# Where the blocks of value matmuls stand inside a portion of an attention kernel

**Trace summary.** One profiled execution on the slowest core, in us unless ns is written; L12 is line 12 of the kernel. 1 busy time (PEld: TensorE's weight loads), 2 busy tenths in 40 slices (PEclk: granted clock), 3 DMA queues, 4 the chain that ended last, 5 costly groups with the idle time before them and its releaser, 6 DMA issues.

```text
span 794.2 us, 16148 instructions
## 1 busy us (share of the span) xinstructions
PE 724.3 (91%) x6240; PEld 477.7 (60%) x6240; DVE 535.6 (67%) x654; ACT 439.6 (55%) x798; POOL 489.1 (62%) x188
## 2 busy tenths in 40 slices
PE   3998989898898899899889899898999999999998
PEld 2886655444444444444444444443478988998897
DVE  4677886787777777778778777778026564456443
ACT  2664425667667667666667766767932333224312
POOL 2530799999999999999999998000026433143300
PEclk9999985999999999999999999999999999999999
DMA  7999985426516515625724733600064224422300
GB/s 228 322 336 373 357 255 67 67 58 120 83 50 113 107 41 98 108 48 90 122 44 81 121 53 72 120 30 29 35 188 128 94 78 135 129 67 80 126 26 26
DMA packets 69712, 93.42 MB, mean 118 GB/s; under 512 B 24288, under 2 KB 47120, under 8 KB 69648
## 3 DMA queue, kind: packets, MB, share of 16 engines
q1 hardware_dynamic: 66480, 89.41, 45.2%
q10 hardware_dynamic: 3168, 3.15, 1.4%
HBM read 53.90 MB, written 38.01 MB: 116 GB/s over the span
## 4 chain that ended last, share of the span: by engine, by line
PE 76%; ACT 8%; DVE 7%; DMA 5%; issue 2%; SPq 1%; POOL 0%; DVEq 0%; ACTq 0%; POOLq 0%
PE ps L522 30%; PE ps L709 18%; PE ps L616 16%; ACT ering L867 7%; PE ps L627 6%; PE ps L602 5%; DVE mx L986 5%; DMA qk_parts<-parts 2%; DMA xin<-in_L_attn_x 1%; DMA w_raw<-in_L_attn_Wo 1%; SPq L406 1%; PE ps L695 0%; DVE parts L938 0%; PE ps L533 0%; DVE xn L928 0%
## 5 line engine op out<-in xcount | busy, mean ns | idle before, releaser
L986 DVE TENSOR_REDUCE mx<-ps 128x2 f32<-128x1024 f32 (+2 forms) x320 | 350.6, 1116 | 99.3 <-PE ps L602 54.4
L867 ACT ACTIVATE ering<-ps 128x512 f32<-128x512 f32 x576 | 307.0, 614 | 143.9 <-PE ps L602 110.8
L616 PE MATMUL ps<-kst,qst 48*128 48x512 f32 (+3 forms) x768 | 234.8, 409 | 47.2 <-ACT ering L867 29.6
L1143 POOL TENSOR_SCALAR lut_tmp<-idx,lut_b 128x1408 f32<-128x1408 int32 (+1 forms) x45 | 232.5, 5167 | 4.6
L616 PEld LDWEIGHTS ps<-kst,qst 48*128 48x128 f32 x768 | 113.3, 189 | 185.9 <-DVE mx L986 68.6
L627 PE MATMUL ps<-qst,kst 50*128 50x512 f32 (+3 forms) x768 | 222.5, 394 | 0.8 <-ACT ering L867 0.8
L709 PE MATMUL ps<-ering,vg 128*32 128x512 f32 (+3 forms) x1536 | 163.5, 514 | 1.0 <-ACT ctx_sb L873 0.5
L1145 POOL TENSOR_TENSOR wf<-wf,lut_tmp 128x1408 f32<-128x1408 f32 (+1 forms) x45 | 147.7, 3283 | 3.8
L627 PEld LDWEIGHTS ps<-qst,kst 50*128 50x128 f32 x768 | 113.1, 190 | 9.5 <-ACT ering L867 7.4
L885 ACT ACTIVATE gated<-ps 128x512 f32<-128x512 f32 (+1 forms) x48 | 28.6, 596 | 116.7 <-PE ps L522 116.7
L1041 DVE TENSOR_TENSOR hid<-ps,gated 128x512 f32<-128x512 f32 x40 | 27.7, 692 | 81.1 <-ACT gated L885 80.9
(11 more groups left out here) (84 smaller groups left out, 946.9 us busy)
## 6 DMA issues: line engine op xcount, KB each, us to landing
qk_parts<-parts SPq DMA_DIRECT2D x32, 512.0 KB, 7.9
qst<-qk_parts SPq DMA_DIRECT2D x96, 128.0 KB, 4.3
kst<-qk_parts SPq DMA_DIRECT2D x96, 128.0 KB, 6.7
context<-ctx_sb SPq DMA_DIRECT2D x16, 512.0 KB, 6.4
xn_turned<-xt SPq DMA_DIRECT2D x8, 512.0 KB, 8.3
v_rows<-v_sb SPq DMA_DIRECT2D x8, 512.0 KB, 6.9
vg<-v_rows SPq DMA_DIRECT2D x32, 128.0 KB, 6.0
xt<-xn_turned SPq DMA_DIRECT2D x8, 512.0 KB, 3.4
```

The lines of the kernel that those rows point to most:

```text
L616: return nc.tensor.matmul(ps_m[i % MBANKS][:, p, o * w:(o + 1) * w], qst[r][rows, heads[o] // PAIR, qb * P:(qb + 1) * P], kst[r][rows, hea ...
L867: nc.scalar.activation(ering[:, u % ERING], unit_bank(r, g, u), ACT.Exp, scale=SCALE).then_inc(exp_done, 1)
L986: nc.vector.tensor_reduce(dst, ps_m[i % MBANKS][:, :, 0:n * w].rearrange("p e (h k) -> p e h k", k=w), AX.X, ALU.max).then_inc(reduced, 1)
L1143: then(nc.gpsimd.tensor_scalar(dst, idx[:, c0:c1], float(v), lut_b[:, v:v + 1], ALU.is_equal, ALU.mult))
```

**Timings so far.**

| what | before |
|---|---|
| time, median of 3 runs | 794.22 us (793.99 to 801.0) |
| the profiled execution: its time, its span | 795.94 us, 794.2 us |
| TensorE busy | 724.3 us (91%) |
| VectorE busy | 535.6 us (67%) |
| ScalarE busy | 439.6 us (55%) |
| idle time of TensorE before the maximum matmuls (L616) | 47.2 us, 29.6 of it ended by L867 on ScalarE |
| mean granted clock of TensorE | 0.985 |

**Computes.**

```python
xn = _layernorm(x, axis=-1)
x = x + attn(xn, Wq, Wk, Wv, Wo, bo) + ffn(xn, lut, gate_idx, up_idx, down_idx)

# attn
q = (x @ Wq).reshape(b, s, H, DH)
k = (x @ Wk).reshape(b, s, H, DH)
v = (x @ Wv).reshape(b, s, H, DH)
scores = jnp.einsum('bqhd,bkhd->bhqk', q, k)
causal = jnp.tril(jnp.ones((s, s), dtype=bool))
scores = jnp.where(causal, scores, -jnp.inf)
attn = jax.nn.softmax(scores / np.sqrt(DH).astype(np.float32), axis=-1)
ctx = jnp.einsum('bhqk,bkhd->bqhd', attn, v).reshape(b, s, D_OUT)
return ctx @ Wo + bo

# ffn: w = lut[idx] for each of the three weights
h = jax.nn.silu(gate) * up
return _ghost_linear(h, down_idx, lut)
```

**Change tried.** In a portion that has a score, the blocks of values that followed on the portion's masks are issued between its first and its second pair of matmuls. Portion 15, without a score, keeps its block behind it. What a block computes and what it waits for stay the same.

```diff
@@ group_steps
         maxed += max_time[i]
+        blocks = [(ahead_v, v) for ahead_v, at in ((-1, b + NMP), (0, b)) for v in range(NV) if VALUE_BEAT[v] == at]
+        if paired:
+            steps[-1] += (blocks,)
         if (ahead, i) == (2, 1):
             assert 2 * s == TURN_UNIT, s
             steps.append(("turn", 1))
-        for ahead_v, at in ((-1, b + NMP), (0, b)):
-            steps += [("values", ahead_v, v) for v in range(NV) if VALUE_BEAT[v] == at]
+        if not paired:
+            steps += [("values", *block) for block in blocks]
@@ context_out_before
         if kind == "beat" and which[1] is not None:
             done = 2 * which[1] + 2
-        elif kind == "values" and which[0] in HALVES:
-            at[ahead] = done
+            blocks = which[2]
+        else:
+            blocks = [(ahead, which[0])] if kind == "values" else []
+        for ahead_v, v in blocks:
+            if v in HALVES:
+                at[ahead_v] = done
@@ beat
-            def beat(first, second):
+            def beat(first, second, blocks=()):
...
                             if o == ns - 1 and not diags:
                                 mm.then_inc(s_done, 1)
+                    if k == 0:
+                        for block in blocks:
+                            values(*block)
                 if masks:
@@ group
-                        i, s = which
+                        i, s, *blocks = which
                         first = (*of, i) if ahead <= left else None
-                        beat(first, None if s is None else (t, r, g, PAIR * s))
+                        blocks = [(t + (r + a) // RING3, (r + a) % RING3, g + a, v) for a, v in (blocks[0] if blocks else ())
+                                  if a >= -begun]
+                        beat(first, None if s is None else (t, r, g, PAIR * s), blocks)
```

**Effect.** Slower: a run takes 7.0% more time than it did.

The kernel with the blocks in the middle takes 858.43 us (median of 4 runs, 847.09 to 873.64) against 794.87 us: slower by a ratio of 1.070 (95% interval 1.065 to 1.075). Its runs differ among each other by the clock that TensorE was granted, 0.963, 0.953, 0.937 and 0.915 on average over the span, and the ratio is that of the first two (847.09 and 854.05 us); the run that was profiled is the last, with 873.64 us and a span of 871.8 us.

A forecast was written before the change was run, and what follows sets the result against it. TensorE was taken to set the pace in attention. ScalarE's waits cancel at some 1.9 us a group, VectorE's add 0.6 to 0.8 us over some 15 groups, 9 to 12 us on 794.87: 803 us, range 790 to 813.

The forecast's parts named there:

- No work is removed, TensorE sets the pace with gaps: Attention stage: TensorE sets the pace, waiting some 2.5 us per 29 us group; ten blocks a group only stand elsewhere.
- ScalarE's waits are a wash: Second pairs: five exponential waits, some 1.9 us a group, disappear; about five of 0.4 us return at next portions.
- VectorE decides: Portions waiting for VectorE's 1224 ns reductions lose the cover of a block: 0.6 to 0.8 us more a group.
- the clearest place: Block at 372.95 before the portion at 374.38: without its 0.60 us some 0.83 are left against 1.3, new wait 0.45.
- Four smaller waits: At four more places in a group, new waits for VectorE's reductions of 0.1 to 0.3 us each.
- The sum, 9 to 12 us: Whole attention stage: 0.6 to 0.8 us more a group over some 15 groups gives 9 to 12 us.
- The way to a faster time that was named: Portions behind blocks find exponentials early, about 1 us a group stays won, near 782 us; chance 0.17 faster by over 1%.

The follow-up runs named there:

- run 148: Not a label: the profiled run of the changed kernel (blocks in the middle), 873.64 us, in which 148 us passed at the half clock.

**Why the prediction was wrong.**

Forecast were 803 us (790 to 813), slower by 8 us; measured were 858.43 us, slower by 63.6 us. The direction was right, the size was not, by two separate errors: the waits behind the moved blocks were put too low, and the granted clock was not in the sum.

**The main cause of the outcome** is that three of the moved blocks, those of portions 6, 9 and 13, no longer cover the waits of the portions behind them. (A portion is a first and a second pair of matmuls and then the masks on the diagonal; a block used to stand behind the masks and now stands between the pairs.) With only these three in the middle a group of four heads took 31.11 us at the full clock and the kernel 835.0 us, against 29.05 us and about 794 us with all blocks behind the masks and 31.43 us and 858.43 us with all in the middle. Shorter work on the other engines takes the loss away in part: from 2.38 us a group to 1.73 us with VectorE's reductions cut to half of their columns, and to 1.10 us with ScalarE's exponentials cut too. Some 0.3 us of the rest lie in portions where no wait is listed; that they are lost on TensorE itself, because a block now parts the two pairs, is argued only.

**No work is removed, TensorE sets the pace with gaps:** right. VectorE and ScalarE are busy in a group as long as before (22.74 against 22.55 us, 20.03 against 20.17 us). Nine blocks a group were moved, not ten: portion 15 kept its block behind it.

**ScalarE's waits are a wash** (five of about 0.4 us go at the second pairs of portions with a block, five come back at the next portion's): right in the list of waits, which has 2.0 us before and 2.1 us after in a group (the five that went were of 0.19 to 0.45 us, the five that came of 0.37 to 0.44), and wrong in time. This is the first step that failed. ScalarE has two exponentials to do behind the masks. The second pair of the next portion waits for the first of them, and the first pair of the portion after that for the second: behind the unmoved block neither was felt after portion 6, now both are. Portion 7 takes 1.50 us from its start to the start of portion 8, instead of 0.68, though the list shows only 0.44 us of it. With the reductions and the exponentials cut to half it took 1.07 us. At portions 6 to 8 the forecast gave a net of some 0.2 us (0.4 us more, 0.22 us less); it was 0.66.

**VectorE decides, 0.6 to 0.8 us a group:** the sum of its listed waits came as forecast, 0.9 us before and 1.7 us after, and the clearest place, the block of 0.60 us behind portion 13, was found: a wait of 0.45 us was forecast behind portion 14, the trace lists 0.53 us at portion 15, and from start to start portions 13 and 14 take 0.77 us more. The rest of the sum was luck. Four smaller waits of 0.1 to 0.3 us were forecast; the list has one more, of 0.51 us at portion 11, and one of 0.22 us at portion 12 is gone. The three rows of the change:

```profile
398.33 0.50 PE L623 MATMUL ps<-kst,qst 48*128 48x512 f32 x1 [0.67 <-DVE mx L998]
...
406.25 0.49 PE L623 MATMUL ps<-kst,qst 48*128 48x512 f32 x1 [0.51 <-DVE mx L998]
...
412.21 0.50 PE L623 MATMUL ps<-kst,qst 48*128 48x256 f32 x4 [0.53 <-DVE mx L998]
```

And that a block lay before the change between any two portions of which one waits for the other's reduction was misread: no block stood behind portions 4, 5, 10 and 11, and just there, at portions 6 and 12, the old order has its two waits for VectorE, of 0.71 and 0.22 us. Nor does VectorE decide: with short reductions nearly three quarters of the loss stayed.

**The sum, 9 to 12 us,** was a sum of listed waits only. From start to start a group grew by 2.38 us, three times that. Over the kernel that is about 39 us, as the old order shows with a group stretched to 31.52 us by added matmuls, which cost 40.4 us.

**The granted clock was left out of the sum**, the second error. It is at one of two levels, 1.0 or 0.5 (2.4 or 1.2 GHz); a row between them holds some of each. In the change it fell six times behind the low stretch at the start of attention; in the profiled run 148 us passed at the half clock, before 24 us. A group that lies for 20.4 us in such a stretch takes 38.1 us for 31.4. Its window, 194.5 to 214.9 us, shows what the engine does there: TensorE is busy for 20.09 of 20.40 us, and the clock is 0.50.

```profile
194.50:214.90 20.40, 20.09 (x117) 8.69 (x109) 10.34 (x11) 10.45 (x19) 19.95 (x6) 0.50 0.22 49
```

Of the 63.6 us about 39 come from the longer groups at the full clock, so about 25 are left for the clock in the median run, by the same subtraction 13 in the fastest and 40 in the slowest. The length of a group by itself does not bring the falls, since the old order kept its clock (0.982 to 0.989) with a group just as long. Five of the six falls come in portion 6, behind a run of waits of 0.37 to 0.67 us. The last wait before one of them, and the block behind it, which takes 1.72 us instead of 1.09:

```profile
193.72 0.49 PE L623 MATMUL ps<-kst,qst 48*128 48x512 f32 x1 [0.67 <-DVE mx L998]
...
194.16 1.72 PE L719 MATMUL ps<-ering,vg 128*32 128x512 f32 x8
```

With shorter waits the profiled runs of the changed order show fewer falls: with the reductions cut to half, where the wait at portion 6 is 0.18 us, two were left and neither in portion 6; with the exponentials cut too, none behind the start. In the old order with both cuts the clock fell twice, right behind waits of 1.69 and 1.00 us. But the unaltered old order has a wait of 0.71 us at portion 6 as well, and it kept its clock.

The Trainium skill, "TensorE: Matmul & The Clock Gate", section "A second HAM failure mode: psum-queue depth-cycling", tells of another kernel, in which TensorE cycles through PSUM banks and pauses shortly and often between groups of matmuls, so that its clock swings between the two levels. The trace agrees in that the levels are 0.5 and 1.0 and the waits ahead of the falls are for PSUM banks; in the 10 us ahead of a typical fall TensorE was 8.04 us busy, against 8.43 us in the same portions of the old order. But equal stretches of the change, with 8.03 to 8.05 us busy in 10, kept the full clock, and with three waits of each group filled by small matmuls (8.89 us busy), though not the two waits right before the fall, the clock still fell and the kernel took 877.8 us. What lets the clock fall, and in some groups only, stays open.

**The way to a faster time that was named,** 782 us if portions behind a block found their exponential early enough: they did not. A masked score is handed on behind the masks, and no block stands there any longer.

**What to carry to other kernels.**

Ask of a block of independent work not only which wait it will cover at its new place, but which it covered at the old one, for every consumer of the work before it: here two exponentials and one reduction. Judge a move by the time from the start of one portion to the start of the next. Here the list of waits showed 0.9 us of a loss of 2.38: a matmul's modelled end covered most of a wait, and the second wait behind the first was not listed at all. And when a change moves the pauses of TensorE, allow in the range for a loss of clock: here it was some 13 to 40 us of a run.

**What the runs showed of the hardware that was not expected.**

- The granted clock of one core can fall within a stage in which TensorE is over 80% busy: six falls of some 3 to 38 us in the profiled run of the change, five of them behind 10 us with 8.04 us busy, while other stretches with as much kept it.
- The falls vary from run to run of one kernel: 847.09 to 873.64 us at mean clocks of 0.963 to 0.915. The old order with as long a group varied by 2 us (832.88 to 834.83).
- Added matmuls with zero weights in three waits of each group did not keep the clock up: 877.8 us against 858.43 us. The waits of 0.44 and 0.67 us right before the fall were not filled.
- At the half clock TensorE was busy for 20.09 of 20.40 us, and the clock stayed down all that time.
